# Second mixture routed from centred rows, with each row's scale applied after the matmuls

### What is the reference?

```python
x = x + tanh(g_xattn[0]) * xattn0(layernorm(x), ctx)
x = x + tanh(g_ffn[0])   * moe0(layernorm(x))            # 8 experts, width 688, top 2
x = x + tanh(g_xattn[1]) * xattn1(ctx, layernorm(x))     # 0.6*sigmoid(si + sj + b) + 0.4*layernorm(x)
x = x + tanh(g_ffn[1])   * moe1(layernorm(x))            # 15 experts + 1 shared, width 176, top 2
# moe1: probs = softmax(xf @ gate_w.T); weights, indices = top_k(probs, 2)
#       y = sum over chosen experts of (silu(xf@w1.T) * (xf@w3.T)) @ w2.T * weight ; + the shared expert
# layernorm: (x - mean) / sqrt(var + 1e-5), no affine part
```

### Which lines change?

Five things are done. The edge term is centred per row before it is added: ACT's tanh also sums its row, and DVE takes the mean off (`edge_shift`); the mix takes off its own mean too (`nmx` = -mean times `cc`). So `xs` after `add_edge` has mean zero in each row, and its variance is a sum of squares, which ACT takes (`squares4`), not DVE. PE turns these centred rows as they are (`turn_x4`), and the logits and the shared tiles come from them without the row's factor. The factor (half of 1/sigma, since the variance is multiplied by 4) is worked out later, in pieces between DVE's routing steps (`half_var`), and is applied to the routing scores (`scale_scores`), to the tanh of shared tiles, and to the shared result in `copy_z`, which also puts the row's mean back. The normalized rows for the gather (`half_norm`) are written on ACT after all squares, and hold half the normalized value; the 0.5 of tanh and of `copy_hT` changes to 1 and 2 to fit.

```diff
+        tanh_sum, edge_shift, edge_mean = (sb(x, [P, NT]) for x in ("tanh_sum", "edge_shift", "edge_mean"))
+        z_scale, z_bias = sb("z_scale", [P, NT]), sb("z_bias", [P, NT])
...
-            rstd(0, x2_var, x2_rstd)
-            rstd(1, x2_var, x2_rstd)
             for b in range(B):
-                if b + 2 < B:
-                    rstd(b + 2, x2_var, x2_rstd)
+                rstd(b, x2_var, x2_rstd)
+            for b in range(B):
                 rstd(b, mix[1].var, mix[1].rstd)
...
-                                         ACT.Tanh, bias=half_si[:, i:i + 1], scale=0.5).then_inc(edge_th, 1)
+                                         ACT.Tanh, bias=half_si[:, i:i + 1], scale=0.5,
+                                         accum_out=tanh_sum[:, i:i + 1]).then_inc(edge_th, 1)
...
+                    late = t - m.S
                     nc.scalar.activation(th[:, r * F1:(r + 1) * F1], psum[r][:, 0:F1], ACT.Tanh,
-                                         scale=0.5).then_inc(m.th_done, 1)
+                                         scale=rs[:, late:late + 1] if late >= NS else 1.0).then_inc(m.th_done, 1)
...
+            def squares4(b):
+
+                act.wait_ge(x4_made, 2 * b + 2)
+                for i in (2 * b, 2 * b + 1):
+                    nc.scalar.activation(xn[:, i, :], xs[:, i, :], ACT.Square,
+                                         accum_out=squares[:, i:i + 1]).then_inc(x4_squared, 1)
+
+            def half_norm(b):
+
+                act.wait_ge(m1.rstd, b + 1)
+                for i in (2 * b, 2 * b + 1):
+                    nc.scalar.activation(xn[:, i, :], xs[:, i, :], ACT.Copy,
+                                         scale=rs[:, i:i + 1]).then_inc(m1.xn_ready, 1)
+
             mix_rows(0)
             mix_rows(1)
+            copy_xnTs(0)
             mix_rows(2)
-            norm_rows(m1, 0)
             mix_rows(3)
-            for b in range(1, B):
-                norm_rows(m1, b)
-                copy_xnTs(b - 1)
-            copy_xnTs(B - 1)
+            copy_xnTs(1)
+            squares4(0)
+            copy_xnTs(2)
+            squares4(1)
+            copy_xnTs(3)
+            squares4(2)
+            squares4(3)
+            for b in range(B):
+                half_norm(b)
...
-                nc.scalar.activation(edge[:, i, :], psum[7][:, 0:H], ACT.Copy, scale=tg[:, 3:4]).then_inc(z_copied, 1)
+                if i == 0:
+                    act.wait_ge(z_terms, 1)
+                nc.scalar.activation(edge[:, i, :], psum[7][:, 0:H], ACT.Identity, bias=z_bias[:, i:i + 1],
+                                     scale=z_scale[:, i:i + 1]).then_inc(z_copied, 1)
...
-            route_exps(m1)
...
                     stage_down1(i)
+                if i == 1:
+                    route_exps(m1)
...
+            nc.vector.tensor_scalar(edge_c[:, 2:3], tg[:, 1:2], -0.3 / H, None, ALU.mult)
...
+                    if m.n == 1 and b in (1, 2):
+                        half_var(b - 1)
...
                     less_best(3)
+                    half_var(2)
...
                 then(nc.vector.tensor_scalar(m.tl, m.filled, 6, None, ALU.logical_shift_right))
+                if m.n == 1:
+                    half_var(3)
...
-                then(nc.vector.tensor_scalar(rc[:, two], rs[:, two], edge_c[:, 1:2], None, ALU.mult))
-                nc.vector.tensor_scalar(cc[:, two], rc[:, two], 1.0, None, ALU.add)
-                nc.vector.scalar_tensor_tensor(out=nmx[:, two], in0=mv[:, two, 0], scalar=-1.0, in1=rc[:, two],
+                then(nc.vector.tensor_scalar(cc[:, two], rs[:, two], edge_c[:, 1:2], 1.0, ALU.mult, ALU.add))
+                nc.vector.scalar_tensor_tensor(out=nmx[:, two], in0=mv[:, two, 0], scalar=-1.0, in1=cc[:, two],
...
-                    last = did(nc.vector.tensor_tensor(xs[:, i, :], edge[:, i, :], xn[:, i, :], ALU.add))
-                after(last)
-                stats(rows_of_x, b, LN_EPS, 1.0, m1.var)
+                    nc.vector.tensor_tensor(xs[:, i, :], edge[:, i, :], xn[:, i, :], ALU.add).then_inc(x4_made, 1)
+
+            def half_var(b):
+
+                two = slice(2 * b, 2 * b + 2)
+                dve.wait_ge(x4_squared, 2 * b + 2)
+                nc.vector.tensor_scalar(ve[:, two], squares[:, two], 4.0 / H, 4.0 * LN_EPS,
+                                        ALU.mult, ALU.add).then_inc(m1.var, 1)
...
-            for i in range(NT):
-                dve.wait_ge(edge_th, i + 1)
-                nc.vector.tensor_scalar(edge[:, i, :], edge[:, i, :], edge_c[:, 0:1], edge_c[:, 0:1],
-                                        ALU.mult, ALU.add).then_inc(edge_ready, 1)
+            for h in range(2):
+                four = slice(4 * h, 4 * h + 4)
+                dve.wait_ge(edge_th, 4 * h + 4)
+                then(nc.vector.tensor_scalar(edge_shift[:, four], tanh_sum[:, four], edge_c[:, 2:3], None, ALU.mult))
+                for i in range(4 * h, 4 * h + 4):
+                    nc.vector.tensor_scalar(edge[:, i, :], edge[:, i, :], edge_c[:, 0:1], edge_shift[:, i:i + 1],
+                                            ALU.mult, ALU.add).then_inc(edge_ready, 1)
+                nc.vector.tensor_scalar(edge_mean[:, four], edge_shift[:, four], -1.0, edge_c[:, 0:1], ALU.mult, ALU.add)
...
+            def scale_scores():
+
+                dve.wait_ge(m1.rstd, B)
+                nc.vector.scalar_tensor_tensor(out=m1.d, in0=m1.d, scalar=2.0, in1=rs[:], op0=ALU.mult, op1=ALU.mult)
+                nc.vector.scalar_tensor_tensor(
+                    out=m1.L2, in0=m1.L2, scalar=2.0, in1=rs[:].unsqueeze(2).to_broadcast([P, NT, E1]),
+                    op0=ALU.mult, op1=ALU.mult).then_inc(m1.shifted, 1)
+                nc.vector.tensor_tensor(z_bias[:], mv[:, :, 0], edge_mean[:], ALU.add)
+                nc.vector.scalar_tensor_tensor(out=z_scale[:], in0=rs[:], scalar=tg[:, 3:4], in1=rs[:],
+                                               op0=ALU.mult, op1=ALU.mult).then_inc(z_terms, 1)
...
             tokens(m1)
+            scale_scores()
             hidden_early(1)
...
-            turn_xn(m1, 0)
+            turn_x4(0)
             for i in range(NT):
                 if i + 1 < NT:
-                    turn_xn(m1, i + 1)
+                    turn_x4(i + 1)
                 logits(m1, i, xnT[:, i, :])
```

More of the change, by code:

```diff
@@ L131, in build @@
         tg = sb("tg", [P, 4])
-        edge_c = sb("edge_c", [P, 2])
+        edge_c = sb("edge_c", [P, 3])
+        tanh_sum, edge_shift, edge_mean = (sb(x, [P, NT]) for x in ("tanh_sum", "edge_shift", "edge_mean"))
+        z_scale, z_bias = sb("z_scale", [P, NT]), sb("z_bias", [P, NT])
         lower = sb("lower", [P, 2 * T])
@@ L496, in exps, with norm_rows @@
                                          accum_out=sm[:, i:i + 1]).then_inc(exp_done, 1)
-            def norm_rows(m, b):
-                act.wait_ge(m.terms, b + 1)
+            def norm_rows(b):
+                act.wait_ge(norms_ready, b + 1)
                 for i in (2 * b, 2 * b + 1):
                     nc.scalar.activation(xn[:, i, :], xs[:, i, :], ACT.Identity, bias=off[:, i:i + 1],
-                                         scale=rs[:, i:i + 1]).then_inc(m.xn_ready, 1)
+                                         scale=rs[:, i:i + 1]).then_inc(mix[0].xn_ready, 1)
             def copy_xnT(m, i, dst):
@@ L542, in _ @@
             copy_xnTs0(1)
-            norm_rows(mix[0], 0)
+            norm_rows(0)
             exps(3)
             copy_xnTs0(2)
-            norm_rows(mix[0], 1)
+            norm_rows(1)
             copy_xnTs0(3)
-            norm_rows(mix[0], 2)
-            norm_rows(mix[0], 3)
+            norm_rows(2)
+            norm_rows(3)
             def route_exps(m):
@@ L778, in centre_router, with norm_terms @@
                                         ALU.add).then_inc(router_ready, 1)
-            def norm_terms(b, rstd, signal):
+            def norm_terms(b):
                 two = slice(2 * b, 2 * b + 2)
-                dve.wait_ge(rstd, b + 1)
+                dve.wait_ge(mix[0].rstd, b + 1)
                 nc.vector.scalar_tensor_tensor(out=off[:, two], in0=mv[:, two, 0], scalar=-1.0, in1=rs[:, two],
-                                               op0=ALU.mult, op1=ALU.mult).then_inc(signal, 1)
+                                               op0=ALU.mult, op1=ALU.mult).then_inc(norms_ready, 1)
             def score_var(b):
@@ L835, in _ @@
                 attend(b - 1)
-                norm_terms(b - 2, mix[0].rstd, mix[0].terms)
+                norm_terms(b - 2)
             attend(B - 1)
-            norm_terms(B - 2, mix[0].rstd, mix[0].terms)
+            norm_terms(B - 2)
             nc.vector.tensor_copy(val32[:], cf[:, C_VAL:C_VAL + 2 * NT])
@@ L864, in route @@
                     if m.n == 0 and b == 1:
-                        norm_terms(B - 1, mix[0].rstd, mix[0].terms)
+                        norm_terms(B - 1)
+                    if m.n == 1 and b in (1, 2):
+                        half_var(b - 1)
```

(11 more changed lines are left out.)

11 lines of the change are left out of this document (5 added, 6 removed).

### What did one profiled run look like?

How to read it: one execution, slowest core, us unless ns; L and a number is a source line. 1 busy time by engine, 2 the same in 40 slices (tenths; PEclk the granted TensorE clock), 3 DMA queues, 4 the chain that set the end, 5 groups by cost and what they waited for, 6 DMA issues and landing times.

```text
span 369.7 us, 6926 instructions
## 1 busy us (share of the span) xinstructions
PE 320.5 (87%) x2144; PEld 184.2 (50%) x2144; DVE 208.5 (56%) x655; ACT 148.9 (40%) x315; POOL 111.6 (30%) x106
## 2 busy tenths in 40 slices
PE   8974599899999999999999999018868999999991
PEld 6643494456555555555555555008434444444440
DVE  1678874754544455555454453494764754555236
ACT  1565413134443433433444343156133455555540
POOL 0021141123243322222222111231043677773310
PEclk9995556999999999999999999755578999999997
DMA  7999919996937461635221111502021232331146
GB/s 233 346 311 317 294 41 291 287 293 176 222 56 227 125 179 32 200 79 132 31 37 14 21 25 15 128 20 97 0 58 30 78 94 89 97 90 57 45 147 225
DMA packets 21147, 48.41 MB, mean 131 GB/s; under 512 B 2600, under 2 KB 11688, under 8 KB 20088
## 3 DMA queue, kind: packets, MB, share of 16 engines
q1 hardware_dynamic: 14680, 35.78, 31.0%
q0 software_dynamic: 6048, 11.28, 13.8%
q10 hardware_dynamic: 384, 0.90, 0.8%
HBM read 37.98 MB, written 9.96 MB: 130 GB/s over the span
## 4 chain that ended last, share of the span: by engine, by line
PE 74%; DVE 13%; DMA 6%; issue 2%; ACT 2%; POOL 1%; SPq 0%; ACTq 0%; DVEq 0%; POOLq 0%
PE bank L1381 27%; PE bank L1355 21%; PE bank L1431 9%; PE bank L1345 6%; PE bank L1194 4%; PE bank L1254 3%; DMA wgu<-results 2%; DMA rows<-x 2%; DVE st L721 2%; DVE z L905 1%; DMA sums<-y_sb,route_dst 1%; DVE z L799 1%; PE bank L1323 1%; PE bank L1274 1%; PE bank L1202 1%
## 5 line engine op out<-in xcount | busy, mean ns | idle before, releaser
L1381 PE MATMUL bank<-wgu,xT 128*64 x320 | 99.2, 464 | 1.6 <-DVE xT L1005 0.9
L1381 PE MATMUL bank<-rows,xT 128*64 128x344 f32 x320 | 99.2, 464 | 0.0
L1355 PE MATMUL bank<-wdn,hT 120*64 (+2 forms) x396 | 89.1, 388 | 4.2 <-ACT hT L579 3.9
L1355 PEld LDWEIGHTS bank<-wdn,hT 120*64 120x64 f32 (+1 forms) x396 | 48.5, 139 | 44.0 <-issue 18.8
L1381 PEld LDWEIGHTS bank<-wgu,xT 128*64 128x64 f32 x320 | 43.0, 139 | 47.4 <-issue 7.9
L419 POOL DMA_INDIRECT sums<-y_sb,route_dst x20 | 31.7, 1585 | 115.4 <-ACT y_sb L617 97.5
L411 POOL DMA_INDIRECT x_in<-rows,route_tok x43 | 42.4, 985 | 57.6 <-DVE route_tok L911 29.0
L985 DVE SCALAR_TENSOR_TENSOR hh<-th,bank 128x344 f32<-128x344 f32 x40 | 20.5, 513 | 58.2 <-ACT th L568 58.2
L1355 PE MATMUL bank<-rows,hT 120*64 120x256 f32 x228 | 52.3, 379 | 0.0
L1381 PEld LDWEIGHTS bank<-rows,xT 128*64 128x64 f32 x320 | 43.1, 140 | 0.0
L568 ACT ACTIVATE th<-bank 128x344 f32<-128x344 f32 x40 | 18.3, 457 | 59.3 <-PE bank L1381 59.3
(11 more groups left out here) (160 smaller groups left out, 447.3 us busy)
## 6 DMA issues: line engine op xcount, KB each, us to landing
wgu<-gu SPq DMA_DIRECT2D x8, 1376.0 KB, 18.8
wdn<-wd SPq DMA_DIRECT2D x8, 720.0 KB, 22.2
wgu<-gu SPq DMA_DIRECT2D x3, 1408.0 KB, 6.6
wdn<-wd SPq DMA_DIRECT2D x5, 576.0 KB, 8.6
rows<-rows SPq DMA_DIRECT2D x8, 256.0 KB, 3.5
wgu<-results SPq DMA_DIRECT2D x4, 512.0 KB, 5.9
wgu<-gu SPq DMA_DIRECT2D x1, 1056.0 KB, 7.8
rows<-xt SPq DMA_DIRECT2D x4, 256.0 KB, 7.8
```

The costliest lines, as they stand in the source:

```text
L1355: last = mm(psum[7][part, 0:H], hT[0:m.wide, j * P:(j + 1) * P][:, part], wd(j), start=(j == 0), stop=(j == m.chunks - 1))
L1381: last = mm(psum[2 * c + g][part, 0:CH0], xT[:, r, k * P:(k + 1) * P][:, part], w, start=(k == 0), stop=(k == KH - 1))
```

### How long did it take before?

| | |
|---|---|
| median of 3 runs | 373.45 us (373.22 to 375.45) |
| profiled execution | 371.48 us |
| its span, first to last instruction | 369.7 us |
| mean granted PE clock | 0.897 |
| busy: PE, DVE, ACT, POOL | 87%, 56%, 40%, 30% |

### Did it help?

The kernel now needs 1.3% less time.

The kernel after takes 369.49 us (median of 4 runs, 369.16 to 370.0); the kernel before, beside it on the same chip, 374.44 (373.22 to 375.45). The ratio is 0.9869 with the interval 0.984 to 0.9897, a gain of 4.95 us. The forecast was 366.8 (363.4 to 370.2), a gain of 6.65. The profiled execution took 369.4 us, its span 367.4, mean granted clock 0.896 (0.897 before); PE, DVE, ACT and POOL are busy 88%, 56%, 42% and 30%.

What follows compares the result with a forecast made beforehand. Serial time ahead of the routed loop, with DVE holding PE back before 250.75, was taken as the bound: 371.48 - 7.4 + 0.65 + 0.1 = 364.8 profiled; from the median 373.45 - 6.65 = 366.8 us, range 363.4 to 370.2.

Steps and rivals of the forecast that it cites:

- the forecast's own part of it: Whole kernel: the range 365.4 to 368.2 us around 366.8, given a chance of 0.62.
- (2): Shared gate-ups, all four at 1.2 GHz, take 9.6 us; permutation 2.4 later, or ACT's order slips: 369.2 us; chance 0.17.
- (3): Gather ahead of the routed loop waits for normalized rows stored too late; with 2 us lost 368.8 us; chance 0.05.
- The low end: Whole kernel: 363.4 us, from all of rival (1) and the low ends of the added costs.
- `edge_c`: One more instruction at the start, adding under 0.1 us.
- The path up to the last addition: Mix and edge term without statistics on DVE: first turn at 241.85, last addition at 246.1 instead of 249.97.
- Turns and logits: PE after the last addition: six logits and four turns, 6.0 us at the low clock; 7.4 us gained.
- What is added on the path: DVE routing behind the logits: `half_var(3)` 0.15 and `scale_scores` 0.5 (bounds 0.3 and 0.8), 0.65 us lost.
- What was hidden stayed hidden: Late row store, edge scaling and pointer scales: covered, the store by 2.5 us ahead of the gather; pointer scales 0.09 each.
- everything as before: From the first routed gate-up on: nothing changes, only some 6.7 us earlier.
- (1): PE stays at 2.4 GHz from 273 to 280 us, ahead of the routed loop: up to 2.7 us more, 364.1; chance 0.13.
- (4): PE enters the routed loop at 1.2 GHz and stays there: slower than before, 20 us of it gives 376.8; chance 0.03.

Runs made afterwards that it cites:

- the repeats: Both kernels profiled once more, no edit: before 1.0002 to itself, 374.51 us; after 0.984 to the kernel before, 368.98 against 374.52 us.
- run 6: Changed kernel plus unread matmuls on PE behind the turns of the first two shared tiles; ratio 0.9784 to the kernel before, 367.43 us.
- run 4: Changed kernel plus 34 unread matmuls of 256 columns on PE ahead of the first turn; ratio 0.995 to the kernel before.
- 9: Changed kernel plus unread matmuls behind the first two shared turns, and two scalings moved behind `owners`; ratio 0.9812 to the kernel before.
- 11: Changed kernel plus unread matmuls ahead of first turn, ahead of third tile's logits and behind first two shared turns, two scalings behind `owners`; 0.9747 to the kernel before.
- 12: The same kernel as 11, unchanged, measured and profiled once more; ratio 0.9785 to the kernel before, median 368.08 us.

### Why was the prediction right?

**The number and the mechanism.** 369.49 lies in the range of 363.4 to 370.2, but not in the forecast's own part of it, 365.4 to 368.2. By the number alone it lies where rivals 2 and 3 were (369.2 and 368.8), and neither of them came. The mechanism is the one forecast; that the time still fell into the range owes something to luck, as the gain was 1.7 us smaller and the base 1.0 us higher, and neither stood among the rivals. The low end should by its own terms be 363.7, not 363.4: 364.1 less 0.27 for the low ends of the added costs and 0.1 for `edge_c`.

**The path up to the last addition** came as worked out: first turn 4.47 us behind the first statistics (4.35 forecast: 241.9 - 237.55), `mix_rows(3)` done at 8.21 (8.15), logits without a gap from 8.53 (8.55).

**Turns and logits** are the term that was mis-sized: 7.0 us gained, not 7.4. I took six logits at 0.66 and four turns at 0.51, 6.0 us. The chain after takes 6.6: the first logits are 1.03 and the last two 1.53. Both lengths stand in the earlier trace rows, as 1.04 and 1.53; I priced the stage by its middle. The squares cost less than my bounds, 0.40 from one square's start to the next with the sum's read overlapped and 0.50 to a copy behind it, 0.90 for two, and PE's pace covers them, as ACT's wait of 0.79 shows.

**What is added on the path** came to 0.53: 0.07 from the logits to the token list (7.00 - 6.93 in the repeats; forecast 0.15) and 0.46 to `owners` (6.93 - 6.47; forecast 0.5). The rule of the Trainium skill, VectorE: DVE Perf Modes, "The DRAIN you can't avoid", that chaining without semaphores saves nothing, would have made `scale_scores` 0.8; the four start 0.07 to 0.20 us apart and the next instruction comes 0.49 after the first, so for these operands the trace still disagrees with it. The same section of the Trainium skill also says that a next operation that is not held starts earlier, which the prediction left out, and with that the trace agrees.

**What was hidden stayed hidden.** The last store is issued at 258.0 and lands by 260.7 to 261.1 (0.36 of SP's and 2.3 to 2.7), the token list is there at 263.57: the cover is 2.5 to 2.9 us, forecast 2.5. The tanh of shared tile 0 waits for PE alone. DVE is done with the edge term 3.09 us before the first read-back of `xs` lets it go on. The pointer scales cost 0.09 each, 564 ns for `copy_z` against 473, and 407 for a late tanh against 314.

**From `owners` to the end** I had said "everything as before". In the stage it holds: 6.5 us at `owners` and at the first y. From there to the last y the repeats lose 0.7 in the loop with the late tiles (68.70 us against 68.04), which no row of my trace of before could show, as that execution had none. The repeats' spans differ by 6.3 us (372.9 and 366.6), but 0.5 of it stands ahead of the first statistics; from there to the end the gain is 5.8, and the forecast's 6.65 lies 0.8 above that. The times of these two executions differ by 5.1 only (374.68 and 369.6), as 1.8 and 3.0 us lie outside their spans; over all executions that part is 1.8 to 3.0 in either kernel, so a single pair doesn't settle it. The forecast gain is outside the interval of the first comparison (0.984 is 6.0 us) and inside that of the second (0.9799 is 7.5 us).

**The absolute number** was 2.7 us low: 1.0 of it is the base, 373.45 by three runs where before's median was 374.44 with the fourth and 374.5 to 376.6 in the later comparisons; 1.7 is the smaller gain, of which the traces account for 0.8.

**Rivals.** (1) did not come by itself: the clock is 0.51 in front of the routed loop in the kernel after; run 6 shows that its price was right up to the first y (2.57 us). (2) The gate-ups took 7.15 and 7.41 us in the two profiles after (7.14 before), not 9.6, and 6.04 to 7.49 in all 14 profiles, so it came in none of them. (3) The gather was released by the token list. (4) The mean clock is 0.896 and 0.905, and in both profiles the second routed gate-up already takes 1.40 us, its price at 2.4 GHz.

### What carries over to other kernels?

Work that is only a factor per row can go behind a chain of matmuls, and what it is worth is read from what stood between two engines' steps: here 4.6 to 5.6 of 7.0 us came from the order and 1.4 to 2.4 from the instructions. Price a stage of many like steps from its whole length in the chain, first and last steps too. And count both kernels from an event ahead of the change, in more than one execution each, before a difference of spans is taken for the change's.

### What did the runs show of the hardware that was not expected?

- The routed loop has 6 to 9 tiles of 3.2 to 4.0 us among those of 2.93 in every profile but the first; ACT's copy then waits up to 1.4 us for PE where 0.55 to 0.7 is usual, though in the tile compared above PE's matmuls had started at the same time. From the first y to the last the loop is 3.8 to 5.9 us longer for it than the 64.20 of the first profile: 3.8 to 5.4 without fillers and 4.3 to 5.9 with them. The first mixture's loop shows none (155.2 us in all profiles). The cause is open; nothing was tried on it.
- PE's clock went from 1.00 to 0.50 in the middle of turns and logits, in run 4 after 14.91 us of filler, while in runs 6, 9, 11 and 12, with the fillers behind the shared turns, it stayed at 1.00 from there into the routed loop.
- An ACT pass that also sums takes a second instruction of 0.19 us, but the next square starts 0.40 us after the first (249.69 to 250.09) and a copy 0.50 (250.09 to 250.59), against 0.28 from a copy to the pass behind it (249.41 to 249.69).
